# New orders of engines and queues in the first two steps and at each step's end, weight work in portions, one block for both parts

## What was changed

It changes orders and waits; every computation stays.

- Step 0: TensorE does the high-by-high products of its first convolution first (conv0_first), before the low parts are there; 8 opening matmuls on ones in place of 12; conv0_on(0, 1) stands between the two conv1_alone. The sync queue issues halos ahead of the gathers of F. VectorE clears the pads of D2 and D3 later.
- Steps 0 and 1: the relu and split of x1 of pair 1 move to the end of step 0, on ScalarE and VectorE; ScalarE takes the mixing of pair 0 as the first work of step 1; TensorE starts that mixing with four groups that don't need x4.
- Each step's end: VectorE's order goes from low_f 0, low_f 1, add_parts 0, add_parts 1, low_4 0 to add_parts 0, low_f 0, add_parts 1, low_4 0, low_f 1.
- Weights of the quantised part: quantised earlier in step 1 than they are summed; GpSimd's blocks of them wait for steps 2, 3 and 4.
- Last step: stage1(7, 0) ahead of the second image's mixing, with VectorE's order to match.
- Both parts are in one block. The engines meet by semaphores (made, last_fields, mx_done), and ScalarE's last copies to the fields stand at the end of the dense part.

```diff
                         for u in range(2):
                             sp.wait_ge(x_split[u], s)
                     load_x(s + 1, 1 - odd)
+                if is_first(s):
+                    for u in range(2):
+                        halos(s, 1, u)
                 for u in range(2):
                     gather_x(s, u)
                     gather(s, 1, u)
-                    halos(s, 1, u)
+                    if not is_first(s):
+                        halos(s, 1, u)
                 if is_first(s):
                     sp.wait_ge(w_ready, NM)
                     sp.dma_start(w_raw[:].rearrange("p n m -> p (n m)")[:, 0:W2], w_int).then_inc(int_in, 16)
-                gather(s, 2, 0)
                 halos(s, 2, 0)
                 halos(s, 2, 1)
+                gather(s, 2, 0)
                 gather(s, 2, 1)
                 gather(s, 3, 0)
                 halos(s, 3, 0)
...
             for g in range(NG):
+                pool.wait_ge(own_ready[1], (2 + g // 3) * 3 + 1)
...
+            pool.wait_ge(own_ready[1], 4 * 3 + 1)
...
                     take_mix(p, 0, range(4, 8))
                     take_mix(p, 1)
                     return
-                relu(s, 1, 0)
-                take_part(s, 2, 0)
-                relu(s, 1, 1)
-                take_part(s, 2, 1)
+                if is_second(s):
+                    take_mix(p, 0)
+                for u in range(2):
+                    if not is_second(s):
+                        relu(s, 1, u)
+                    take_part(s, 2, u)
                 if is_first(s):
                     for n in range(3, NM):
                         high_w(n)
                     high_mix()
-                else:
+                elif not is_second(s):
                     take_mix(p, 0)
                 high_2(s, 0)
                 halo_2(s)
...
                 if not is_first(s):
                     take_mix(p, 1)
                 take_part(s, 4, 1)
-                high_f(s, 0)
-                high_f(s, 1)
+                for u in range(2):
+                    high_f(s, u)
+                    if is_first(s):
+                        relu(1, 1, u)
                 high_4(s, 0)
                 copy_4(0)
                 high_4(s, 1)
...
             act.wait_ge(sum_done, 2 * PAIRS - 2)
             for q in range(4):
                 nc.scalar.activation(fields_phase(keep, NB - 1, 0, q), values_phase(keep, NB - 1, 0, q), ACT.Copy)
+            act.wait_ge(sum_done, 2 * PAIRS)
+            for q in range(4):
+                last = nc.scalar.activation(fields_phase(keep, NB - 1, 2, q), values_phase(keep, NB - 1, 2, q),
+                                            ACT.Copy)
+            last.then_inc(keep.last_fields, 1)
...
+            def sum_weights():
                 w_q = keep.w_q
...
             low_x(0, 0, 1)
             low_w(1)
             low_w(2)
-            clear_pads(2)
-            clear_pads(3)
-            dve.wait_ge(zeroed, 6)
             def low_mix():
                 dve.wait_ge(w_hi, NM + 2)
...
                     turn_back(p - 1, 0)
                     turn_back(p - 1, 1)
                     add_up(p - 1, 0, *before)
+                    turn_s1(p, 0)
                     add_up(p - 1, 1, *before)
-                    turn_s1(p, 0)
-                    largest(p - 1, *before)
                     turn_back(p, 0)
                     add_up(p, 0, odd, batch)
+                    largest(p - 1, *before)
+                    turn_s1(p, 1)
                     largest_last(0)
-                    turn_s1(p, 1)
                     turn_back(p, 1)
                     add_up(p, 1, odd, batch)
                     largest_last(1)
                     return
-                split(s, 1, 0)
-                if has_finish(s):
-                    turn_s1(p - 1, 1)
-                split(s, 1, 1)
+                if is_first(s):
+                    dve.wait_ge(zeroed, 2)
+                if not is_second(s):
+                    split(s, 1, 0)
+                    if has_finish(s):
+                        turn_s1(p - 1, 1)
+                    split(s, 1, 1)
                 if is_first(s):
                     for n in range(3, NM):
                         low_w(n)
                     low_mix()
+                    clear_pads(2)
                 add_parts(s, 2, 0)
+                if is_first(s):
+                    clear_pads(3)
+                    dve.wait_ge(zeroed, 6)
                 add_first(s, 2, 1)
                 split_2(s, 0)
                 add_second(s, 2, 1)
...
                     add_up(p - 1, 0, *before)
                 if is_first(s):
                     weight_peaks()
+                if is_second(s):
+                    quantise_weights()
                 split(s, 3, 0)
                 split(s, 3, 1)
                 if is_first(s):
                     top_weights()
                 if is_second(s):
-                    quantise_weights()
+                    sum_weights()
                     dve.wait_ge(fields_zeroed, 1)
                 if has_finish(s):
                     add_up(p - 1, 1, *before)
                     largest(p - 1, *before)
                     into_fields(*before)
-                low_f(s, 0)
+                if is_first(s):
+                    low_f(s, 0)
+                    split(1, 1, 0)
+                add_parts(s, 4, 0)
+                if is_first(s):
+                    weight_scales()
+                else:
+                    low_f(s, 0)
+                add_parts(s, 4, 1)
+                low_4(s, 0)
                 low_f(s, 1)
                 if is_first(s):
-                    weight_scales()
-                add_parts(s, 4, 0)
-                add_parts(s, 4, 1)
-                low_4(s, 0)
-                if not is_first(s):
+                    split(1, 1, 1)
+                else:
                     turn_s1(p, 0)
                 low_4(s, 1)
...
                     pe.wait_ge(added[u], s * 2)
                 weights(s, 1)
                 conv(s, u, 0, 0, 0, True).then_inc(conv0_done[u], 1)
+
...
+            def conv0_first(u):
+                for n, (w, x) in enumerate(((0, 0), (1, 0), (0, 1))):
+                    if n == 0:
+                        pe.wait_ge(x_hi[u], 1)
+                        pe.wait_ge(w_hi, 1)
+                    elif n == 1:
+                        pe.wait_ge(w_ready, 1)
+                    else:
+                        pe.wait_ge(x_split[u], 1)
+                    for d in range(3):
+                        last = nc.tensor.matmul(conv_sums(0, u)[:, 0, :], w_hl[:, w, 0, d, :],
+                                                D[0][u][:, x, :, 4 * d:4 * d + RUN], start=n == 0 and d == 0,
+                                                stop=n == 2 and d == 2, skip_group_check=True)
+                last.then_inc(conv0_done[u], 1)
...
-            def mix(p, u):
+            def mix(p, u, rows_first=0):
                 mix_ready(p, u)
+                for g in range(rows_first):
+                    mix_rows(p, u, g)
                 mix_x4_ready(p, u)
-                for g in range(8):
+                for g in range(rows_first):
+                    mix_x4(p, u, g)
+                for g in range(rows_first, 8):
...
                     pe.wait_ge(zt_done, p * 2 + GRANT)
                     for u in range(2):
                         stage3(p - 1, u)
+                    stage1(p, 0)
                     mix_ready(p, 1)
+                    mix_x4_ready(p, 1)
                     for g in range(4):
                         mix_rows(p, 1, g)
-                    mix_x4_ready(p, 1)
-                    for g in range(4):
                         mix_x4(p, 1, g)
-                    stage1(p, 0)
+                    stage3(p, 0)
                     for g in range(4, 8):
                         mix_rows(p, 1, g)
                         mix_x4(p, 1, g)
-                    stage3(p, 0)
                     stage1(p, 1)
                     stage3(p, 1)
                     return
                 if is_first(s):
-                    conv0(0, 0)
-                    conv0(0, 1)
+                    conv0_first(0)
+                    conv0_first(1)
                     conv0_on(0, 0)
                     conv1_alone(0, 0)
+                    conv0_on(0, 1)
                     conv1_alone(0, 1)
-                    conv0_on(0, 1)
                 else:
                     if is_second(s):
                         conv0_on(1, 0)
...
                         conv0_on(s, 0)
                         conv0(s, 1)
                         conv0_on(s, 1)
-                    mix(p, 0)
+                    mix(p, 0, 4 if is_second(s) else 0)
                     conv1_alone(s, 0)
                     conv1_alone(s, 1)
                 conv1(s, 0)
...
                     stage1(p, 0, 1)
             pe.wait_ge(ones_set, 1)
-            for _ in range(12):
+            for _ in range(8):
```

(51 more changed lines are left out.)

## What the kernel has to compute

```python
x1 = relu(conv2d(x, w1, b1, pad=2, dil=2))
x2 = relu(conv2d(cat(x, x1), w2, b2, 2, 2))
x3 = relu(conv2d(cat(x, x1, x2), w3, b3, 2, 2))
x4 = relu(conv2d(cat(x, x1, x2, x3), w4, b4, 2, 2))
fea = relu(cat(x, x1, x2, x3, x4))                 # 160 channels
fea = einsum('ij,bcjk,lk->bcil', H, fea, H)        # DCT of rows and columns
x = conv2d(fea, w6, b6, 1, 1) + x
# second part; fake_quant rounds to 4 bits with a scale from the largest value of the whole tensor
y = relu(conv1x1(fake_quant(x), fake_quant(v1)))           # 32 -> 192 planes
y = relu(depthwise3x3(fake_quant(y), fake_quant(v2)))
out = conv1x1(fake_quant(y), fake_quant(v3)) + x           # 192 -> 32
```

## Baseline

| | before |
|---|---|
| time, median of 3 runs | 408.85 us (408.65 to 411.19) |
| the profiled execution: time, span | 409.67 us, 407.9 us |
| mean granted TensorE clock | 0.983 |
| TensorE matmul busy | 375.8 us (92%) |
| TensorE weight load busy | 274.2 us (67%) |
| VectorE busy | 291.0 us (71%) |
| ScalarE busy | 235.3 us (58%) |
| GpSimd busy | 16.3 us (4%) |

### Profiler output for the unedited kernel

How to read it: one execution, slowest core, us unless ns; L and a number is a source line. 1 busy time by engine, 2 the same in 40 slices (tenths; PEclk the granted TensorE clock), 3 DMA queues, 4 the chain that set the end, 5 groups by cost and what they waited for, 6 DMA issues and landing times. The chain is left out here.

```text
span 407.9 us, 8046 instructions
## 1 busy us (share of the span) xinstructions
PE 375.8 (92%) x2881; PEld 274.2 (67%) x2881; DVE 291.0 (71%) x545; ACT 235.3 (58%) x377; POOL 16.3 (4%) x17
## 2 busy tenths in 40 slices
PE   8699599899999999899999999999987598999986
PEld 8477488587878768686877878687764243455532
DVE  5665646966894686678478748846886699677876
ACT  4433935562774567367546846653675598177761
POOL 6000000810000000000000000000000000000000
PEclk9999889999999999999999999999999699999999
DMA  7736234333513443342335235133300000000004
GB/s 234 217 91 170 53 77 110 104 89 78 139 45 93 101 140 79 82 88 94 89 89 160 57 77 112 33 90 90 91 0 3 0 1 0 2 2 3 2 21 185
DMA packets 19533, 32.56 MB, mean 80 GB/s; under 512 B 4528, under 2 KB 11568, under 8 KB 19504
## 3 DMA queue, kind: packets, MB, share of 16 engines
q1 hardware_dynamic: 18864, 31.14, 29.0%
q10 hardware_dynamic: 640, 1.03, 1.1%
HBM read 11.38 MB, written 2.10 MB: 33 GB/s over the span
## 5 line engine op out<-in xcount | busy, mean ns | idle before, releaser
L734 PE MATMUL sums_ps<-D,w_hl 128*128 128x512 f32 x504 | 122.7, 399 | 4.8 <-DVE part L486 2.4
L734 PEld LDWEIGHTS sums_ps<-D,w_hl 128*128 128x128 f32 x504 | 93.7, 188 | 34.9 <-issue 4.6
L822 PE MATMUL mix_ps<-mix_hl,F_hl 128*128 128x288 f32 x360 | 66.2, 302 | 5.6 <-ACT Y L380 3.0
L380 ACT ACTIVATE Y<-mix_ps 128x288 f32<-128x288 f32 x120 | 48.6, 411 | 26.1 <-PE mix_ps L826 14.8
L822 PEld LDWEIGHTS mix_ps<-mix_hl,F_hl 128*128 128x128 f32 x360 | 56.6, 194 | 8.6 <-issue 4.2
L480 DVE TENSOR_TENSOR part<-mix_ps,part 64x512 f32<-64x512 f32 x16 | 11.1, 693 | 38.1 <-PE mix_ps L778 37.7
L318 ACT ACTIVATE r<-sums_ps,bias_sb 64x512 f32<-64x512 f32 x28 | 19.1, 683 | 32.0 <-PE sums_ps L734 31.4
L826 PE MATMUL mix_ps<-mix_hl,X 96*128 96x288 f32 x120 | 35.8, 303 | 0.0
L1027 ACT ACTIVATE q_I<-ps,w_bias 128x1024 f32 x24 | 25.4, 1110 | 16.6 <-PE ps L1258 16.6
L363 ACT ACTIVATE X<-part 32x512 fp32r<-32x512 f32 x32 | 20.2, 631 | 24.9 <-DVE part L486 24.5
L1258 PE MATMUL ps<-q_q,diag 64*64 64x512 bf16 x576 | 33.3, 389 | 0.4 <-DVE q_q L1120 0.4
(11 more groups left out here) (131 smaller groups left out, 521.6 us busy)
## 6 DMA issues: line engine op xcount, KB each, us to landing
D<-D SPq DMA_DIRECT2D x88, 126.0 KB, 2.3
x_own<-in_x_pads SPq DMA_DIRECT2D x16, 288.0 KB, 3.5
F<-r SPq DMA_DIRECT2D x64, 64.0 KB, 2.0
F<-in_x_mix SPq DMA_DIRECT2D x16, 128.0 KB, 2.4
F<-part SPq DMA_DIRECT2D x32, 64.0 KB, 2.0
xb<-in_x_res SPq DMA_DIRECT2D x8, 256.0 KB, 2.8
out<-q_res SPq DMA_DIRECT2D x8, 256.0 KB, 2.0
w_raw<-in_w_conv SPq DMA_DIRECT2D x6, 192.0 KB, 3.6
```

Of the source, the lines that this page charges most:

```text
L380: nc.scalar.activation(Y[:, u, g], banks(p, u)[:, g % 4, 0:MIX], ACT.Copy).then_inc(y_out, 1)
L734: last = nc.tensor.matmul(conv_sums(s, u)[:, bank, :], w_hl[:, wp, n, d, :], D[f][u][:, xp, :, 4 * d:4 * d + RUN], start=start and d == 0 ...
L822: nc.tensor.matmul(y, F_hl[u][:, xp, h, k], mix_hl[:, wp], start=n == 0, stop=False, skip_group_check=True)
```

## Expected

TensorE was taken to bound the dense part, so gains come only where it waits, runs slowly or the largest-value chain ends late: 3.4 + 3.7 + 2.5 + 1.4 + 2.0 = 13.0 us, so about 395.8 us, range 391.5 to 401.5.

## Timing with the edit

The kernel now needs 3.2% less time.

| | before | after |
|---|---|---|
| time, median | 409.0 us, 4 runs (408.65 to 411.19) | 397.6 us, 4 runs (394.81 to 399.16) |
| the profiled execution: time, span | 409.67 us, 407.9 us | 397.4 us, 395.6 us |
| mean granted TensorE clock | 0.983 | 0.987 |
| TensorE matmul busy | 375.8 us (92%) | 372.0 us (94%) |

The ratio is 0.9675, with a 95% interval of 0.9633 to 0.9717: faster by 3.2%. Between the medians it is 11.4 us (a quotient of 0.972), between the two spans 12.3 us.

A forecast was written before the change was run, and what follows sets the result against it.

The forecast's parts named there:

- The first mixing: Steps 0 to 1: waits of 1.25 and 3.05 us for x4's low part and ScalarE shrink to 0.6 us; gain 3.7 us.
- The clock: Behind the first mixing's wait: 10 us at clock 0.75 return to full clock without the wait; gain 2.5 us.
- Step 0: Start of the kernel: TensorE's waits of 1.93 and 1.47 us for x1's halos go; gain 3.4 us.
- Step 1 to 2: TensorE's 1.37 us wait for late add_parts goes, with GpSimd's work moved away as well; gain 1.4 us.
- Later steps: Steps after step 2: almost no waits there, so no gain is counted.
- The feared way to a slower kernel: Later second-image low_f delays a load and halos: 2.5 us waiting in each of seven steps, about 417 us; slower: 0.03.
- The end: VectorE's idle 0.97 us before low_f and 0.59 us at the blocks' border go, stage1 earlier; gain some 2 us.

## Review

### Why the prediction was right

The forecast was 395.8 us, 391.5 to 401.5; 397.6 us was measured (409.0 before). The direction and the main cause were right, one of its terms was wrong, and the number came near in part by luck.

**The main cause.** The largest part of the gain stands around the first mixing, in step 1. In the kernel before, VectorE was late there with the low part of x4 (a wait of 1.25 us); ScalarE did two relus and two partial sums of the next pair before it evicted the mixing, and TensorE stood for 3.05 us in the middle of eight groups, with the clock down behind it. From the end of step 0 to the first DCT stage the trace of the kernel before takes 42.8 us and that of the changed kernel 35.7: 7.1 of the 12.3 us between the two spans. Two parts of the change make it up, one behind the other:

- VectorE's order at the end of step 0 (the sums of x4 ahead of the low part of the second image's F). With VectorE's new order alone, at every step's end, put on the kernel before, the stretch took 39.1 us, 3.7 less.
- The border itself: ScalarE's mixing first, the relus and splits in the step before, four groups that don't need x4. With the border and the new order of step 0 put on the kernel before, the stretch took 35.9 us and the wait for ScalarE was 0.2 us; with the border alone taken out of the changed kernel it took 39.4 us. So the border is worth 3.2 to 3.6 us on top of the order.

In whole times the border with step 0's order gave 403.3 us against 412.1 beside it (ratio 0.9818, 0.975 to 0.9886), the order at every step 405.2 us against 412.1 (ratio 0.9891, 0.9796 to 0.9986), and the changed kernel without the border took 400.3 us, 2.7 us more. The first two runs share the order at the end of step 0, so what they gained can't be added up, and their intervals overlap: that one of them is the larger is not shown.

**The first mixing, forecast 3.7 us, nearly right.** Both its waits (1.25 and 3.05 us) were forecast to leave 0.6 us; they left 0.16, so 4.1 us were gained. In the trace the stages from the first mixing's approach to its end are 1.41 + 4.73 = 6.1 us shorter, which holds these 4.1 us and 1.8 us of slow clock.

**The clock, 2.5 us, right in size, too simple as a term.** It was forecast that without the wait the clock would not fall, and that this is worth 25% of 10 us. A window of the kernel before and one of the changed kernel (length, busy time of PE, PEld, DVE, ACT and POOL, granted clock, busy share of the DMA engines, GB/s):

```profile
50.00:55.00 5.00, 5.00 (x19) 4.61 (x19) 0.00 (x0) 1.64 (x4) 0.00 (x0) 0.51 0.46 115
...
50.00:60.00 10.00, 9.61 (x46) 7.52 (x45) 7.77 (x16) 4.66 (x9) 0.00 (x0) 1.00 0.43 99
```

The slow clock made TensorE's work 2.6 us longer in the kernel before (1.8 us in the mixing, 0.8 in the 12 matmuls behind it), and that is gone. A run in which only idle time was filled, with 17 matmuls on ones in the kernel before, had 1.00 there too, and took 409.3 us against 412.1 (ratio 0.9948, 0.9911 to 0.9985). So the fall belongs to the idle time. The Trainium skill says the same in general (TensorE: Matmul & The Clock Gate, "Part 1: The HAM clock gate"): the clock is set by how busy TensorE was lately, and knows two levels, 1.2 and 2.4 GHz; this trace agrees, with 0.51 as the granted clock of 50 to 55 us before, close to half. But a slow clock need not cost what it takes. Two traces had nearly the same wait for ScalarE there and the same order: in the changed kernel without the border 2.28 us, with a clock of 0.68 for the 5 us behind it, and in the kernel before with the order alone 2.26 us, with a clock of 1.00. The second ran into a new wait of 1.03 us for a halo of x1, and the stretch took 39.1 us against 39.4. A clock of 0.68 for 5 us is 1.6 us of loss, and the stretch is only 0.3 us longer for it: by these two traces most of the slow clock was hidden behind that copy. In the changed kernel the last of these halos is issued 7 us earlier. In the run with the filled waits the stretch was only 0.6 us shorter in the trace, with a wait of 1.53 us for the halo, while the runs gained 2.1 us (0.6 to 3.7): how much the clock gives without the earlier halo is not settled.

**Step 0, 3.4 us, wrong.** This is the step that failed. It was forecast that the waits for x1's halos (1.93 and 1.47 us) would go, and with them 3.4 us. They fell to 1.14 and 0, but the stage ended only 0.58 us earlier (30.48 to 29.90 us), since TensorE then waited 0.68 and 1.94 us for the halos of x2: 3.76 us of waits in place of 3.40. The stage is shorter at all only because the first convolution starts at 4.91 us in place of 6.48, behind fewer opening matmuls. With step 0 as it was and all else changed the kernel took 397.75 us, the changed kernel's 397.6. The forecast took a wait's length for its worth and did not ask when the next operand would be there. It comes through a chain on VectorE, the queues and a late copy. The chain of waits of the kernel after, 10 to 32 us (start, length, what):

```profile
18.73 0.19 DVE D L641
18.94 0.69 DVE part L493
19.63 0.68 DVE D L484 x2
...
21.80 0.77 DVE D L484 x2
22.58 0.61 SPq L219
23.19 0.04 issue
23.23 4.40 DMA D<-D
27.63 0.04 issue
27.68 2.39 PE mix_ps L760 x9
```

L641 is the last of the pads' clearing. The change took it (2.9 us) out of the way of x1's halos and put it ahead of x2's, where by the trace it costs 0.4 us: TensorE's sums were ready at 18.50 us, VectorE took them at 18.94.

The late copy is the larger part. That copy of 126 KB took 4.4 us, where the median of all such copies is 2.3 us; with 2.3 it would have landed before TensorE was free for it (at 25.74 us), so the wait of 1.94 us, by this estimate from the trace, is the copy's lateness. The Trainium skill gives about 2 us of fixed cost for a DMA of the gpsimd path (DMA: Bandwidth & Descriptors, "Anatomy of one DMA — SWDGE (gpsimd) path"), most of it the receipt of the last write; these copies are issued by the sync queue, their median of 2.3 us is near that, and 4.4 us is nearly twice it. In its last 2 us the DMA engines had little left to do; between 25 and 26 us they were busy 30% of the time, between 26 and 27 us 4%:

```profile
24.00:25.00 1.00, 1.00 (x6) 0.81 (x5) 1.00 (x3) 0.00 (x0) 0.00 (x0) 1.00 1.04 222
25.00:26.00 1.00, 0.74 (x4) 0.26 (x2) 0.73 (x1) 0.22 (x1) 0.00 (x0) 1.00 0.30 74
26.00:27.00 1.00, 0.00 (x0) 0.00 (x0) 0.47 (x2) 0.46 (x1) 0.00 (x0) 1.00 0.04 6
```

In all four traces with step 0 changed this copy, the last of x2's halos, is late: 4.4, 4.3, 4.0 and 3.9 us. In the six with step 0 as before it took 2.6 to 2.9 us; in three of them another, the one that ScalarE issues, took 4.5 to 4.9 us (4.6 in the kernel before), and none of TensorE's waits is for it. So the lateness on TensorE's path goes with the changed step 0; its cause stays open.

**Step 1 to 2, 1.4 us, more than forecast.** The wait of 1.37 us for VectorE's late sums is gone, and so is one of 0.63 us further on that was not counted; stage to stage it is 2.25 us (37.85 to 35.60). The forecast gave this to the earlier weight work and GpSimd together with the order. The order alone, on the kernel before, gave 0.47 us: it removes the wait ahead of the convolution, but then 1.64 us appear ahead of the mixing. With the weights' work in one piece again in the changed kernel the step takes 37.40 us, with 1.65 us there: so the weights' portions give the other 1.8 us. GpSimd's blocks and VectorE's operations with two inputs in SBUF hold each other up: a low part of F took 1.96 us in place of 1.21, or took its 1.21 us and GpSimd's instruction 2.39 in place of 1.04. VectorE's operations with one input in PSUM took 0.68 us in both kernels. The Trainium skill states this (SBUF — State Buffer, "SBUF: two separate sides"): one pair of ports is shared by the two engines and held by whoever starts first, for a whole instruction; the trace agrees. In the whole kernel's time that run was 397.96 us, so this part is shown in the stage and not in the total.

**Later steps, nothing counted, 1.3 us.** From the third step to the seventh the trace is 1.3 us shorter, and a step without waits for copies takes 35.46 us where it took 35.72. With the old order in steps 1 to 7 the kernel took 399.0 us (ratio 0.9694, 0.963 to 0.9758), too near to tell, but the shortest step in its trace took 35.82 us. The feared way to a slower kernel, 2.5 us of new waiting in each of these steps because the second image's low part of F comes later, did not show.

**The end, 2.0 us, right.** From the last step's DCT to the tensor's peak it is 1.88 us less. With VectorE's order alone it was 0.90 us less; the other 0.98 us are the earlier stage1, the peaks' order and the single block together, which were not parted by a run.

**What took some back.** The first convolution of the second part was 0.79 us longer in the trace, at a clock of 0.50 from 307 to 312 us and 0.82 for the next 5, where before it was 0.54 from 320 to 325 us and then 1.00. Its waits for VectorE are the same; only when the clock comes back differs, and over all traces the same stretch took from 27.8 to 29.0 us.

The sum of the terms was 13.0 us. In the trace 2.82 of them failed in step 0, 0.12 at the end, and 0.79 were lost in the second part; 0.87 more than forecast came at the first mixing with its clock, 0.85 at step 2 and 1.30 in later steps. That gives the 12.29 us between the traces: the misses nearly balanced, and that was luck.

### What to carry to other kernels

When TensorE waits for another engine in the middle of a row of evictions, look at what stands in that engine's queue ahead of them: here the border, with VectorE's order ahead of it, was the largest gain. Before a wait is counted as a gain, ask when the operand of the wait after it lands; a wait for a chain of eviction, split and copy moves to the next link, and a slow clock can hide behind the same chain. Take a part out and put it in alone, and before the two numbers are compared look whether both runs hold the same edits. Here 2.7 us (taken out) stood against 7 (put in), and the second run also held the new order at the end of step 0, worth 3.7 us in the trace; compared over one stretch of the traces, with that order on both sides, they agree: 3.6 and 3.2 us.

### What the runs showed of the hardware

- The copies of step 0's first halo land at very different times with the same program ahead of them: TensorE's wait for it was 1.1, 1.3, 3.0 and 3.5 us in the four traces with the changed step 0. Where the wait was 3.0 and 3.5 us, the next 5 us were at a clock of 0.66 and 0.68; where it was 1.1 and 1.3 us, at 1.00. Between 5 and 10 us the DMA engines are busy for 98% of the time or more in these four.
- A wait isn't followed by the same clock each time: 2.28 us of waiting were followed by 0.68 in one kernel, 2.26 us at nearly the same place by 1.00 in another. In the changed kernel's four runs the mean clock and the time went together, from 0.983 and 399.16 us to 0.990 and 394.81 us.
- A copy of 126 KB between partitions can take 4.4 us, nearly twice its median of 2.3 us, with the DMA engines busy 30% and 4% of its last two whole microseconds.
- VectorE's operations with two inputs in SBUF and GpSimd's lengthen each other: 1.96 us in place of 1.21 on one side, 2.39 in place of 1.04 on the other.
